# Text attention: another order for residual work, value products, text keys and mask products

### What is the reference?

```python
h = tokenise(x)                                   # 8 x 256 x 256
h = concatenate([h, quantised_table[x_txt]], 1)   # 8 x 288 x 256
# attention of layernorm(h): q, k, v from W_UQ and the latent c_kv = x @ W_DKV
scores = einsum("bqhd,bkhd->bhqk", q, k) / sqrt(16)
probs = softmax(where(causal, scores, -inf))
h = h + einsum("bhqk,bkhd->bqhd", probs, v).reshape(b, t, d) @ W_O
# then layernorm, router, top 2 of 8 experts, their weighted sum, layernorm
```

### What was edited?

The last image's residual sum, its statistics and its normalisation move from steps 1 and 2 to steps 2, 3 and 5, and GpSimd's part of the last image's statistics moves behind the text scaling of batch 3. The 32 value products of a batch are split: the first key tile's 16 stay before the first turn, the second's 16 go behind the second half's scores. The text keys are turned, copied out and weighed batch by batch, behind the second turn; the banks of the turned keys and of the context change places, and with them the waits. The text mask is added by one product with 128 columns of weights a bank in place of four with 32, from a copy of the mask that GpSimd makes at the start. Five idle products are issued behind the first scores of the first image.

```diff
         mask_tb = tris[:, 64 + RG * P:NTRI].rearrange("p (c k) -> p c k", c=RG)
+
+        mask_t = region[:, o:o + 2 * NT].bitcast(BF16)
+        o += 2 * NT
         assert o <= (E - 1) * DC * FF
...
             sem(f"s_{n}") for n in ("mv2", "rstd2", "n2", "n2t", "n2te", "lg", "lge", "n2st"))
-        s_tS, s_tmax, s_texp, s_trs, s_tP, s_tT, s_ttx, s_tpv, s_tpx, s_tca, s_tcx = (
-            sem(f"s_t{n}") for n in ("S", "max", "exp", "rs", "P", "T", "tx", "pv", "px", "ca", "cx"))
+        s_tm, s_tS, s_tmax, s_texp, s_trs, s_tP, s_tT, s_tTx, s_ttx, s_tpv, s_tpx, s_tca, s_tcx = (
+            sem(f"s_t{n}") for n in ("m", "S", "max", "exp", "rs", "P", "T", "Tx", "tx", "pv", "px", "ca", "cx"))
         s_tte = [sem(f"s_tte{i}") for i in range(2)]
...
         TG = 4
-        turned_ps, turned_tx, ctx_ps = (b_pv[0], b_misc), b_proj, b_pv[1]
+        turned_ps, turned_tx, ctx_ps = (b_pv[0], b_misc), b_pv[1], b_proj
         one_slot = work[:, 0:2304].bitcast(BF16).rearrange("p (n s) -> p n s", n=TOP * TILES)
...
             split_values(0)
+            for c in range(RG):
+                last = nc.gpsimd.tensor_copy(mask_t[:, 32 * c:32 * c + 32], mask_a)
+            last.then_inc(s_tm, 1)
+
             def rows_of_table():
...
                         src = probs[:, s, groups, keys]
+                        if keys.start and b >= 2:
+                            pool.wait_ge(s_tTx, b - 1)
                         last = nc.gpsimd.tensor_tensor(dst, src, rsum[:, s, groups, None].broadcast_to(list(src.shape)),
...
                     last.then_inc(s_tP, 1)
-            text_scale(0)
-            text_scale(1)
-            after_rstd(B - 1)
-            for b in range(2, B):
+            for b in range(B):
                 text_scale(b)
+                if b == 3:
+                    after_rstd(B - 1)
             after_rstd(B)
...
                 nc.scalar.activation(pt_txt[:, b % 2, 1, :], turned_ps[1][:], ACT.Copy).then_inc(s_tte[1], 1)
-            def text_keys_out(g):
-                act.wait_ge(s_tT, 2 * TG * (g + 1))
-                if g:
-                    act.wait_ge(s_tpx, g)
-                nc.scalar.activation(ptx, turned_tx[:], ACT.Copy).then_inc(s_ttx, 1)
+            def text_keys_out(b):
+                act.wait_ge(s_tTx, b + 1)
+                if b >= TG:
+                    act.wait_ge(s_tpx, b - TG + 1)
+                at = b % TG * P
+                nc.scalar.activation(ptx[:, at:at + P], turned_tx[:, at:at + P], ACT.Copy).then_inc(s_ttx, 1)
             def text_context(g):
-                act.wait_ge(s_tpx, g + 1)
+                act.wait_ge(s_tpx, TG * (g + 1))
                 src = ctx_ps[:].rearrange("p (b f a q) -> p f b a q", b=TG, f=2, a=2)
...
                     text_exp(b, 0)
+
+                if b == 3:
+                    text_keys_out(0)
+                if b >= 3:
+                    text_keys_out(b - 2)
+                if b < B:
                     text_exp(b, 1)
...
                     text_turned_out(b - 1)
-                if b and b % TG == 0:
-                    text_keys_out(b // TG - 1)
                 if b % TG == 1 and b > 1:
...
                 norm_stats([h_all[:, B * IT + i, :] for i in range(TT)], stats, mv).then_inc(s_mv, 1)
-            def after_attention(b):
-
+            def attention_sum(b):
                 dve.wait_ge(s_o, b + 1)
...
                 last.then_inc(s_att, 1)
-                dve.drain()
+
+            def attention_stats(b):
                 for i in range(IT):
...
                 last.then_inc(s_mv2, 1)
+
+            def after_attention(b):
+                attention_sum(b)
+                dve.drain()
+                attention_stats(b)
             def after_norm(b, dst):
...
                     text_turned_out(b - 1, 0)
+                if b == 2:
+                    attention_sum(B - 1)
+                if b == 3:
+                    attention_stats(B - 1)
                 if b < B:
...
                     text_turned_out(b - 1, 1)
-                if b == 1:
-                    after_attention(B - 1)
-                if b == 2:
+                if b == 5:
                     after_norm(B - 1, n2)
...
                 scores(b, 0)
+                if b == 0:
+                    idle_products(5, b_proj)
                 if b >= 2:
...
                     pe.wait_ge(s_ke, B + 1)
+                    pe.wait_ge(s_tm, 1)
                 groups = (2 * half, 2 * half + 1)
-                for c in range(RG):
-                    for r in groups:
-                        rows = slice(32 * r, 32 * r + 32)
-                        nc.tensor.matmul(b_score[r][32 * c:32 * c + 32, NI:T], mask_a[rows, :],
-                                         mask_b[rows, RG - 1, P - NT:P], start=True, stop=False, skip_group_check=True)
+                for r in groups:
+                    rows = slice(32 * r, 32 * r + 32)
+                    nc.tensor.matmul(b_score[r][:, NI:T], mask_t[rows, :], mask_b[rows, RG - 1, P - NT:P],
+                                     start=True, stop=False, skip_group_check=True)
                 for f in range(2):
...
                     pe.wait_ge(s_cx, 4 * (B - 1) + 2)
-                    if half:
-                        pe.wait_ge(s_lge, B - 1)
-                if b and b % TG == 0 and half == 1:
-                    pe.wait_ge(s_ttx, b // TG)
                 for i in range(2):
...
                                                    src[:, kt * P:kt * P + P], ident[:])
-                if half == 1:
-
-                    at = b % TG * P
-                    last = nc.tensor.transpose(turned_tx[:, at:at + P],
-                                               probs_tx[:, b % 2].rearrange("p r k -> p (r k)"), ident[:])
                 last.then_inc(s_tT, 1)
-            def text_weigh(b):
-
-                for half in range(2):
-                    pe.wait_ge(s_tte[half], b + 1)
-                if b % TG == 0:
-                    if b:
-                        pe.wait_ge(s_tcx, b // TG)
-                    else:
-                        pe.wait_ge(s_att, B)
-                for kt in range(2):
-                    for f in range(2):
-                        for r in range(RG):
-                            src = pt_txt[:, b % 2, r // 2, kt * NI + r % 2 * P + f * 2 * NT:kt * NI + r % 2 * P + (f + 1) * 2 * NT]
-                            at = (b % TG * 2 + f) * 2 * NT
-                            last = nc.tensor.matmul(ctx_ps[32 * r:32 * r + 32, at:at + 2 * NT],
-                                                    v_all[:, b, kt, f * P + 32 * r:f * P + 32 * r + 32], src,
-                                                    start=(b % TG == kt == f == 0), stop=False, skip_group_check=True)
-                last.then_inc(s_tpv, 1)
-
-            def text_weigh_text(g):
-                pe.wait_ge(s_ttx, g + 1)
-                for j in range(TG):
-                    for f in range(2):
-                        for r in range(RG):
-                            rows = slice(32 * r, 32 * r + 32)
-                            at = (2 * j + f) * 2 * NT
-                            last = nc.tensor.matmul(ctx_ps[rows, at:at + 2 * NT], v_txt[rows, TG * g + j, f, :],
-                                                    ptx[rows, at:at + 2 * NT], start=False, stop=True,
-                                                    skip_group_check=True)
+            def text_turn_keys(b):
+
+                pe.wait_ge(s_tP, 2 * b + 2)
+                if b >= 2:
+                    pe.wait_ge(s_ttx, b)
+                elif b == 0:
+
+                    pe.wait_ge(s_att, B)
+                at = b % TG * P
+                nc.tensor.transpose(turned_tx[:, at:at + P], probs_tx[:, b % 2].rearrange("p r k -> p (r k)"), ident[:]
+                                    ).then_inc(s_tTx, 1)
+
+            def text_weigh(b, kt):
+
+                if kt == 0:
+                    for half in range(2):
+                        pe.wait_ge(s_tte[half], b + 1)
+                    if b % TG == 0:
+                        if b:
+                            pe.wait_ge(s_tcx, b // TG)
+                        else:
+
+                            pe.wait_ge(s_lge, B - 1)
+                for f in range(2):
+                    for r in range(RG):
+                        src = pt_txt[:, b % 2, r // 2, kt * NI + r % 2 * P + f * 2 * NT:kt * NI + r % 2 * P + (f + 1) * 2 * NT]
+                        at = (b % TG * 2 + f) * 2 * NT
+                        last = nc.tensor.matmul(ctx_ps[32 * r:32 * r + 32, at:at + 2 * NT],
+                                                v_all[:, b, kt, f * P + 32 * r:f * P + 32 * r + 32], src,
+                                                start=(b % TG == kt == f == 0), stop=False, skip_group_check=True)
+                if kt:
+                    last.then_inc(s_tpv, 1)
+
+            def text_weigh_text(b):
+                pe.wait_ge(s_ttx, b + 1)
+                for f in range(2):
```

(26 more changed lines are left out.)

### Where does the old version spend its time?

The page is one execution under the profiler, slowest core; times in us unless marked ns, Lnnn a source line. Parts: engine busy times, 40 slices in busy tenths (PEclk is TensorE's granted clock), DMA queues, the critical chain, the costliest instruction groups (busy, mean ns, idle before and its releaser), DMA issues.

```text
span 701.1 us, 18093 instructions
## 1 busy us (share of the span) xinstructions
PE 610.6 (87%) x7072; PEld 507.8 (72%) x7073; DVE 346.4 (49%) x698; ACT 280.8 (40%) x703; POOL 266.8 (38%) x320
## 2 busy tenths in 40 slices
PE   8799999999998898861799999999999999999700
PEld 6556667676676664551699999999999999999600
DVE  5467788887887756426823223232322323223155
ACT  2656747667345254410042423324233332423123
POOL 6100101101021024400247766555554655555347
PEclk9889999999999996655799999999999999999955
DMA  7766574866211541187122222212222221222143
GB/s 246 265 214 195 187 253 131 276 193 209 61 48 58 216 176 68 26 330 236 34 66 39 38 37 37 38 30 38 37 38 38 31 43 31 38 37 37 18 150 126
DMA packets 36664, 76.54 MB, mean 109 GB/s; under 512 B 6176, under 2 KB 24800, under 8 KB 34432
## 3 DMA queue, kind: packets, MB, share of 16 engines
q1 hardware_dynamic: 26880, 64.17, 26.7%
q0 software_dynamic: 9728, 11.56, 10.4%
HBM read 62.98 MB, written 12.73 MB: 108 GB/s over the span
## 4 chain that ended last, share of the span: by engine, by line
PE 65%; DVE 10%; ACT 7%; issue 6%; DMA 5%; POOLq 2%; DVEq 2%; POOL 2%; SPq 1%; ACTq 0%
PE quad L734 22%; PE bank L745 21%; DMA region<-table 4%; ACT region L984 3%; DVE work L1149 3%; PE bank L1530 2%; PE bank L1508 2%; PE bank L1408 2%; ACT region L952 2%; PE quad L1481 2%; PE bank L723 1%; DVE part L1087 1%; PE quad L1418 1%; PE quad L1448 1%; ACT scratch L974 1%
## 5 line engine op out<-in xcount | busy, mean ns | idle before, releaser
L734 PEld LDWEIGHTS quad<-work,scratch 128*128 128x128 f32 x1376 | 160.2, 192 | 3.6 <-ACT work L471 1.5
L734 PE MATMUL quad<-work,scratch 128*128 128x128 f32 x1376 | 160.8, 275 | 1.0 <-ACT work L471 1.0
L745 PE MATMUL bank<-region,work 128*128 x688 | 155.5, 379 | 0.0
L745 PEld LDWEIGHTS bank<-region,work 128*128 128x128 f32 x688 | 127.4, 190 | 15.6
L419 POOL DMA_INDIRECT sum_rows<-work x43 | 85.6, 1992 | 112.1 <-DVE work L652 109.0
L649 DVE TENSOR_TENSOR work<-bank,work 128x256 f32<-128x256 f32 x43 | 18.3, 425 | 179.1 <-PE bank L745 179.1
L471 ACT ACTIVATE work<-bank 128x256 f32<-128x256 f32 x43 | 16.6, 385 | 221.0 <-PE bank L723 221.0
L479 ACT ACTIVATE work<-quad,scratch 128x128 f32<-128x128 f32 x344 | 93.7, 392 | 4.6 <-PE quad L734 4.6
L1149 DVE TENSOR_REDUCE work<-quad 128x4 f32<-128x1024 f32 (+1 forms) x48 | 56.5, 1220 | 20.2 <-PE quad L1444 14.8
L984 ACT ACTIVATE region<-quad 128x1024 f32<-128x1024 f32 x48 | 46.7, 1030 | 32.3 <-PE quad L1481 30.9
L952 ACT ACTIVATE region<-region 128x1000 f32<-128x1000 f32 x52 | 53.8, 1041 | 14.1 <-DMA region<-table 13.7
(11 more groups left out here) (220 smaller groups left out, 836.2 us busy)
## 6 DMA issues: line engine op xcount, KB each, us to landing
region<-table SPq DMA_DIRECT2D x64, 500.0 KB, 4.6
region<-w SPq DMA_DIRECT2D x16, 1024.0 KB, 8.7
region<-sum_rows SPq DMA_DIRECT2D x9, 256.0 KB, 4.8
work<-x_patches SPq DMA_DIRECT2D x8, 256.0 KB, 4.9
n_rows<-region SPq DMA_DIRECT2D x8, 256.0 KB, 3.3
sum_rows<-region SPq DMA_DIRECT2D x8, 256.0 KB, 3.9
out<-region SPq DMA_DIRECT2D x8, 256.0 KB, 2.3
work<-b SPq DMA_DIRECT2D x1, 1024.0 KB, 5.3
```

Of the source, the lines that this page charges most:

```text
L734: last = nc.tensor.matmul(hid[par][c // 4][:, c % 4 * P:c % 4 * P + P], w1_cur[:, par, k, c * P:c * P + P], xg_t[:, k, :], start=(k == 0), ...
L745: last = nc.tensor.matmul(y_ps[par][:, 0:D], h_t[:, par, c, :], w2_sb[:, e, c, :], start=(c == 0), stop=(c == FC - 1))
```

### What were the times without the change?

| what | before |
|---|---|
| time, median of 3 (698.62 to 700.62) | 700.52 us |
| the profiled execution: its time, and the span of its core | 703.17 us, 701.1 us |
| mean granted TensorE clock | 0.923 |
| TensorE busy | 610.6 us (87%) |
| VectorE, ScalarE, GpSimd busy | 346.4, 280.8, 266.8 us |
| TensorE in the chain that ended last | 65% |

### Did it help?

Faster: a run takes 1.1% less time than it did.

The changed kernel takes 690.53 us, median of 15 runs (685.11 to 693.19), against 698.9 us for the kernel before, measured beside it (15 runs, 691.69 to 705.67). The ratio is 0.9889 with a 95% interval of 0.9864 to 0.9914: about 7.8 us faster, with 6.5 us forecast.

What follows compares the result with a forecast made beforehand. The prediction took the text steps to be bound by TensorE and a ring of engines at once; gains of 1.0, 1.5, 1.2, 2.0, 0.3 and 0.5 us sum to 6.5 us, so 700.5 becomes 694.0 us, between 689.0 and 698.0.

Steps and rivals of the forecast that it cites:

- The router's logits: Text step 1: the turn of the second half no longer waits for the router's logits, gaining 1.0 us.
- The residual work: Text steps 2 and 3: the last image's normalisation, 1.44 us on VectorE ahead of the maxima, is spread out, gaining about 1.5 us.
- The text keys weighed batch by batch: Text stage: text-key products shrink to an eighth behind each batch, gaining 1.2 us, plus 2.0 us at the end.
- The end's lump: Text stage's end: 64 products taking 1.93 us become 8, gaining 1.7 us; with the turned keys' copy, 2.0 us.
- The mask products: Text mask: larger mask products gain 0.3 us.
- The idle products in the first image: First image: five idle products fill part of a 1.45 us gap; a later clock loss may shrink: 0.5 us.
- The strongest way to the other side: Text steps: smaller pieces drop TensorE's clock earlier, giving back 5 us; with residual sum in the ring, 703 us; slower 0.05.

### Why was the prediction right, and where its sum was not?

The forecast was 694.0 us, between 689.0 and 698.0: a gain of 6.5 us, of which 6.0 us were work and waits that leave TensorE's path and 0.5 us the idle products and TensorE's clock. Measured were 690.5 us, a gain of 7.8 us (ratio 0.9889). The main cause of the measured gain is that TensorE no longer waits long in the first text steps, above all for work that the last image's residual sum, statistics and normalisation delayed. That pays twice: the waits themselves go, and TensorE's clock, which in the profiled executions fell behind such waits, though not behind each of them, stays up more often. With this residual work alone put back where it was, the changed kernel took 696.5 us (695.5 us without the slowest of ten runs) in place of 690.5 us, so 5 to 6 us came back.

How much is path and how much is clock? The mean granted clock was recorded for the runs of the changed kernel and of the experiments. A straight line of time against clock through 28 runs of the kernel before, those that the ratios use, gives 694.9 us at a clock of 0.945, one through 15 runs of the changed kernel gives 690.9 us: 4.0 us at equal clock. (The 28 runs were timed in two groups; by one alone it is 2.9 us, by the other 4.8 us, and by all 36 recorded runs 4.3 us, so this is good to about 1 us.) The rest, some 4 us, goes with the mean clock's rise from 0.937 to 0.947; the line of before has a slope of 4.0 us per 0.010. For the residual work put back the same reading (9 runs) gives 692.9 us at 0.945, so 2.0 us of path, and 3 to 4 us of clock. Such a line shows that time and clock go together, not which comes first. The price of the clock itself is shown by two text steps with the same TensorE work: 4.28 and 4.39 us at full clock in the changed kernel, 6.62 us each at 0.50 with the residual work put back.

The terms, one by one:

- The router's logits, 1.0 us forecast, since the second turn of step 1 no longer waits for them. From the second scores of step 1 to the first of step 2 the kernel before took 5.7 us, the changed one 4.2 us, both at full clock: 1.5 us. The mechanism is what the traces show; no run put this wait back alone.
- The residual work, 1.5 us forecast for steps 2 and 3, since the normalisation no longer stands ahead of the maxima. The path was sized well (2.0 us at equal clock). What was missed is that TensorE's wait of 1.2 us for GpSimd's scaling, which comes with this work (1.26 us with the work put back, 0.18 us with most of it spread alone in the kernel before), can also let the clock fall for the steps behind it.
- The text keys weighed batch by batch, 3.2 us forecast: 1.2 us for the first four batches, 2.0 us at the stage's end. Put back by group, the keys cost 1.3 us in the medians, which is within the uncertainty. This term was sized too large, for four reasons. The end's lump of 1.93 us had been measured at half clock; at full clock the same products take 1.10 us. The forecast let an eighth of that lump remain, counting its 64 records as products; the profile lists each product as two records, and 16 of the 64 remain, a quarter, 0.43 us. Four such pieces take 1.7 us, so weighing by batch is no less work than a lump of 1.10 us, only at another place; and an eighth behind each of four batches leaves half of 1.65 us by its own words, so 0.8 us and not 1.2 us. Last, the copy of the turned keys was not ahead of the last eviction: that eviction waited for the turn of the keys on TensorE, and the copy ran behind it, off the path.
- The mask products, 0.3 us forecast: nothing measurable. With four small products again the kernel took 690.2 us.
- The idle products in the first image, 0.5 us forecast, as part of a gap that they fill. The gap is as long with them, so they save nothing there. But from the scores ahead of them to the text stage it takes 2.0 us less with them, in the mean of eight profiles. The clock from 28 to 50 us was 1.00 in three of the four executions with them and 0.92 in the fourth, and between 0.84 and 0.92 without. So the term was right in kind (a later loss of clock shrinks) and too small. Without them the kernel took 694.3 us by four runs, though the interval of that ratio overlaps with that of the whole change.
- The strongest way to the other side was that smaller pieces let the clock fall earlier and five steps lose 1 us each. On average the clock rose instead. But it can fall in the new order too: with the residual work put back, a step took 6.62 us at half clock against 5.70 us in the kernel before (whose lump of text keys, 1.65 us for four steps, comes on top). So the new order is the dearer one at half clock, and at full clock the old order's steps 3 and 4, with the residual work spread, took 4.27 and 4.57 us (the lump, 1.10 us for four steps at full clock, again on top), against 4.28 and 4.39 us in the changed kernel: most of what these steps gained rests on the clock.

So the forecast came out well in part by luck, because two errors cancelled: lumps priced at half clock, and too much of them, made the path's share too large (6.0 us forecast, about 4.0 us read at equal clock), and the clock was priced at 0.5 us where it goes with some 4 us.

Of TensorE's clock the Trainium skill says in "TensorE: Matmul & The Clock Gate", section "HAM oscillation — how this bites in real kernels", that waits for DMA between batches of products make TensorE fall back to its slow rate, so that the next batch starts cold. The traces agree with that only in part, for waits on other engines: with the residual work put back, the turn behind a wait of 1.26 us took 1.06 us in place of 0.66 us, while a wait of 1.55 us in the kernel before was followed by a turn at full speed.

What stays open: which single wait decides over the clock, in the runs that were not profiled above all, and where in the kernel their clock is lost, since the mean clock is that of the whole span. With the text keys by group the clock fell in the text stage although the residual work was spread. Spreading the statistics and the normalisation alone in the kernel before gained 0.5% of the 1.1%, so that part is not sufficient by itself. No run took back the split of the value products.

### What carries over to other kernels?

Read the granted clock before taking a duration from a trace: a lump that was measured at half clock is not worth its length once the change lifts the clock. When TensorE is the bound but waits a microsecond or more on side work now and then, the side work's place matters more than its length, since the wait can cost the next steps their clock (here 6.62 us a step in place of 4.3 us). And compare more than one execution: here the two profiles differ by twice what the medians do.

### What did the runs show of the hardware?

The fall of the clock is no fixed function of the program. The runs of the changed kernel have mean clocks from 0.942 to 0.955 and times from 693.19 to 685.11 us in step with them. Waits of 1.2 to 1.6 us in the text stage were followed by the lower clock, at once or within 2 us, in four of the eight profiled executions (after 1.24, 1.26, 1.28 and 1.54 us), while waits of 1.28, 1.45 and 1.55 us (the last in two executions) were not; and the clock also fell behind shorter waits, once behind 0.57 and 0.26 us. In the first image three executions kept the full clock behind waits of 2.04 to 2.42 us. Ahead of the text rows' output product TensorE waits 1.57 us in all profiles: in four executions at full clock the product then took 1.99 us, in two others, at full clock up to the wait, 3.54 and 3.57 us. TensorE, busy for 46.8 of 54.4 us with idle products in its work, had a clock of 0.94 and was no quicker for it.
